# Ring attention on Trainium2: the weighted sum of a step, issued in two halves of its columns with one score piece between them

**Profiler page.** One profiled execution on the slowest core, in us unless ns is written; L12 is line 12 of the kernel. 1 busy time (PEld: TensorE's weight loads), 2 busy tenths in 40 slices (PEclk: granted clock), 3 DMA queues, 4 the chain that ended last, 5 costly groups with the idle time before them and its releaser, 6 DMA issues.

```text
span 3374.7 us, 46707 instructions
## 1 busy us (share of the span) xinstructions
PE 2950.0 (87%) x16728; PEld 1315.7 (39%) x16728; DVE 2407.9 (71%) x4819; ACT 1733.6 (51%) x2366; POOL 403.7 (12%) x583
## 2 busy tenths in 40 slices
PE   3799999799993788559999989999649999999995
PEld 1334444366661222223444435666422333333324
DVE  6888888255555999688888844555648888888874
ACT  1266666533224888324666663332134777777772
POOL 2011111100000233211111110000000000000001
PEclk8699999899996899778999999999867999999997
DMA  4310110000000000140111000000060111111001
GB/s 107 93 28 19 28 28 10 1 1 0 0 1 11 0 1 1 28 127 27 28 28 28 19 1 1 0 0 1 17 157 26 29 34 34 32 27 26 19 6 30
DMA packets 65389, 88.52 MB, mean 26 GB/s; under 512 B 11448, under 2 KB 41784, under 8 KB 64440
## 3 DMA queue, kind: packets, MB, share of 16 engines
q1 hardware_dynamic: 65192, 85.93, 10.3%
HBM read 59.94 MB, written 22.54 MB: 24 GB/s over the span
## 4 chain that ended last, share of the span: by engine, by line
PE 46%; DVE 6%; issue 3%; ACT 2%; SPq 2%; DMA 1%; POOL 1%; DVEq 0%; POOLq 0%; ACTq 0%
PE psum L553 11%; PE psum L678 11%; PE psum L658 10%; PE psum L854 6%; PE psum L843 3%; DVE m_max L575 1%; ACT e_t L772 1%; PE psum L549 1%; PE psum L687 1%; SPq L495 1%; DMA k_dram<-k_parts 1%; DVE q_stack L1376 1%; PE psum L269 1%; PE psum L1025 1%; DVE h_tok L237 1%
## 5 line engine op out<-in xcount | busy, mean ns | idle before, releaser
L575 DVE TENSOR_REDUCE m_max<-psum 128x4 f32<-128x512 f32 (+4 forms) x2304 | 1389.7, 654 | 260.8 <-PE psum L553 248.8
L772 ACT ACTIVATE e_t<-psum 128x1024 f32<-128x1024 f32 (+3 forms) x1280 | 1077.1, 893 | 538.2 <-PE psum L658 534.8
L553 PE MATMUL psum<-k_stack,q_stack 96*128 96x512 bf16 (+3 forms) x3328 | 812.6, 320 | 10.7 <-DVE m_max L575 6.4
L658 PE MATMUL psum<-q_stack,k_stack 120*128 120x512 bf16 (+4 forms) x2560 | 661.7, 349 | 5.8 <-ACT e_t L772 3.5
L678 PE MATMUL psum<-e_t,v_all 128*9 128x512 f32 (+3 forms) x5120 | 589.2, 532 | 12.4 <-POOL e_t L795 10.9
L553 PEld LDWEIGHTS psum<-k_stack,q_stack 96*128 96x128 bf16 x3328 | 269.2, 99 | 643.4 <-DVE m_max L575 408.3
L854 PE MATMUL psum<-h_t,k_stack 128*128 128x512 f32 x1024 | 465.3, 598 | 7.9 <-DVE e_t L942 7.9
L983 ACT ACTIVATE e_t<-psum 128x512 f32<-128x512 f32 x256 | 152.0, 597 | 496.6 <-PE psum L854 496.5
L942 DVE TENSOR_TENSOR e_t<-e_t,psum 128x512 f32<-128x512 f32 x256 | 175.1, 686 | 288.4 <-ACT e_t L983 286.8
L658 PEld LDWEIGHTS psum<-q_stack,k_stack 97*128 97x128 bf16 (+1 forms) x2560 | 232.1, 98 | 214.2 <-ACT e_t L772 37.7
L795 POOL TENSOR_SCALAR_AFFINE_SELECT e_t<-e_t 128x512 f32<-128x512 f32 x256 | 162.4, 634 | 925.6 <-ACT e_t L772 925.6
(11 more groups left out here) (176 smaller groups left out, 2103.4 us busy)
## 6 DMA issues: line engine op xcount, KB each, us to landing
q_stack<-q_dram SPq DMA_DIRECT2D x144, 192.0 KB
q_dram<-q_parts SPq DMA_DIRECT2D x120, 128.0 KB, 2.4
k_stack<-k_dram SPq DMA_DIRECT2D x48, 192.0 KB
k_stack<-k_dram SPq DMA_DIRECT2D x96, 48.0 KB
k_stack<-in_w SPq DMA_DIRECT2D x2, 2048.0 KB, 8.5
k_dram<-k_parts SPq DMA_DIRECT2D x24, 128.0 KB
q_stack<-m_t SPq DMA_DIRECT2D x128, 24.0 KB
q_stack<-in_zero_rows SPq DMA_DIRECT2D x3, 768.0 KB
```

The lines of the kernel that those rows point to most:

```text
L553: ins = pe.matmul(psum[:, bank, o0:o0 + w], q_stack[0:SROWS, head, q0:q0 + P], k_stack[0:SROWS, k_head, k0:k0 + w], start=not diagonal, st ...
L575: dve.tensor_reduce(dst, src, AX.X, ALU.max).then_inc(score_free, 1)
L658: ins = pe.matmul(psum[:, 3 + 2 * p + j, off:CH], k_stack[0:rows, k_head, kt * P:(kt + 1) * P], q_stack[0:rows, head, q0:(h + 1) * CH], st ...
L772: act.activation(e_t[:, k % 2, 2 * p:2 * p + 2, off:CH], psum[:, 3 + 2 * p:5 + 2 * p, off:CH], ACT.Exp).then_inc(e_ready, 1)
```

**Timings so far.**

| what | value |
|---|---|
| median of 3 runs | 3378.0 us (3376.75 to 3378.2) |
| profiled execution | 3376.43 us, span 3374.7 us |
| mean granted TensorE clock | 0.924 |
| PE (TensorE matmul) busy | 2950.0 us, 87% |
| DVE (VectorE) busy | 2407.9 us, 71% |
| ACT (ScalarE) busy | 1733.6 us, 51% |
| L553, row-major score pieces, all layers | 812.6 us |
| L658, transposed scores, all layers | 661.7 us |
| L678, weighted sums, all layers | 589.2 us |

**Task.**

```python
def step(carry, kv):
    num, den = carry
    k_blk, v_blk = kv
    s_blk = jnp.einsum('bhqd,bhkd->bhqk', q, k_blk) * scale
    m = jnp.max(s_blk, axis=-1, keepdims=True)
    e = jnp.exp(s_blk - m)
    num = num + jnp.einsum('bhqk,bhkd->bhqd', e, v_blk)
    den = den + jnp.sum(e, axis=-1, keepdims=True)
    return ((num, den), None)
...
(num, den), _ = jax.lax.scan(step, init, (kb, vb))
return num / den
...
x = x + 0.5 * _L0_ffn_ref(...)          # causal attention and experts
x = x + _L0_attn_ref(...)               # state space scan
x = x + 0.5 * _L0_ffn_ref(...)
x = x + 0.5 * _L1_ffn_ref(...)
x = x + _L1_attn_ref(_layernorm(x, axis=-1), L1_attn_w_q, L1_attn_w_k, L1_attn_w_v, L1_attn_w_o)   # ring attention
x = x + 0.5 * _L1_ffn_ref(...)
```

**Modification.** In the ring attention, `weigh` is called twice for a step, first on columns 0 to 255 and then on 256 to 511, with the first of the pieces of the third part between the two calls. The first and the last step of a unit keep the weighted sum whole, and so does the causal attention. Where no pieces are left, the two halves stand directly behind each other. The signal that the weighted sum is done goes out behind the second half. Bank plan and order of the pieces stay the same.

```diff
-            def weigh(pe, u, k):
+            def weigh(pe, u, k, c0=0, c1=CH):
+
                 b, g, _ = unit(u)
                 h, kt, off, diag = span(u, k)
...
                 for s in range(HPG):
                     head = g if causal else HPG * g + s
                     v0 = b * v_seq + kt * v_stride + head * (HD + 1)
-                    ins = pe.matmul(psum[32 * s:32 * s + HD + 1, PV, off:CH], v_flat[:, v0:v0 + HD + 1],
-                                    e_t[:, k % 2, s, off:CH], start=kt == 0,
+                    cols = slice(max(off, c0), c1)
+                    ins = pe.matmul(psum[32 * s:32 * s + HD + 1, PV, cols], v_flat[:, v0:v0 + HD + 1],
+                                    e_t[:, k % 2, s, cols], start=kt == 0,
                                     stop=k == NK - 1 or causal and k == K0 - 1)
-                ins.then_inc(pv_done, 1)
+                if c1 == CH:
+                    ins.then_inc(pv_done, 1)
...
+                        n0, n1 = done_by[u, k, 2]
+                        between = 0 if causal else min(1, n1 - n0)
                         if k or u:
-                            weigh(pe, *((u, k - 1) if k else (u - 1, NK - 1)))
-                        for n in range(*done_by[u, k, 2]):
+                            of = (u, k - 1) if k else (u - 1, NK - 1)
+                            if causal or of[1] in (0, NK - 1):
+                                between = 0
+                                weigh(pe, *of)
+                            else:
+                                weigh(pe, *of, 0, CH // 2)
+                                for n in range(n0, n0 + between):
+                                    score_pe(pe, n)
+                                weigh(pe, *of, CH // 2, CH)
+                        else:
+                            between = 0
+                        for n in range(n0 + between, n1):
                             score_pe(pe, n)
```

**After the run.** The edit cost 1.2% of the run time.

| | before | after |
|---|---|---|
| median | 3377.38 us (4 runs) | 3418.86 us (4 runs, 3418.07 to 3419.64) |
| ratio | | 1.0124, 95% interval 1.0108 to 1.014 |
| span of the profiled execution | 3374.7 us | 3417.1 us |
| PE / DVE / ACT busy | 2950.0 / 2407.9 / 1733.6 us | 2975.2 / 2441.9 / 1734.1 us |

The kernel became 41.5 us slower. The same stretch of windows as in the earlier trace rows, now of the changed kernel: TensorE is still busy without a gap at a granted clock of 1.00, but ScalarE's work in 50 us falls from 35.54 to 33.70 us. Fewer steps fit in the same time. (Columns: busy time and instructions of PE, PEld, DVE, ACT, POOL, then clock, DMA share, GB/s.)

What follows compares the result with a forecast made beforehand. The prediction took TensorE to bound the ring attention: 0.21 us in each of about 182 split steps, 38 us, plus 1 us for the last ten, on 3378 us gave about 3417 us, range 3398 to 3430 us.

Steps and rivals of the forecast that it cites:

- TensorE is the limit there: Ring attention: TensorE busy all 50 us of a window, VectorE 43.86 us, ScalarE 35.54 us; VectorE idles 0.33 us for TensorE.
- The forecast's other side: Ring attention: earlier piece feeds VectorE, idleness shrinks some 0.15 us a split step, about 3350 us; faster by over 0.2%: chance 0.05.
- A part of the sum does not shrink with its columns: Weighted sum: about 0.12 us of each sum is fixed, so two halves take 1.10 us against 0.98 us whole.
- The piece in the middle takes 0.31 us: Piece between the halves: takes 0.31 us, as the piece ahead of the sum does, 0.09 us more than elsewhere.
- the 0.22 us of the last piece: Score pieces elsewhere in a step: about 0.22 us apart, from 0.44 us for two.
- The forecast 0.21 us a step: Each split step on TensorE's path: 0.12 us fixed part plus 0.09 us entry of the middle piece.
- The last ten steps, with no pieces left, add 0.1 us each: Split steps with no pieces left: the last ten add perhaps 0.1 us each, 1 us.

**Why the prediction was right.**

**Main cause.** The change is 41.5 us slower (3377.38 to 3418.86 us) because TensorE, which sets the pace of the ring attention, changes once more in each of 182 steps from the float32 matmuls in strips (9 columns of weights, four heads side by side) to a matmul over the full width and back. Each such pair of passages costs 41.5 / 182 = 0.23 us. With the two halves back to back and the score pieces behind them the kernel took 3379.69 us, a ratio of 1.0005 (0.9995 to 1.0014) to the kernel before: without the extra passage the loss is gone, though the number of matmuls is that of the change. With three parts and two pieces between them it took 3460.81 us, 83 us over the kernel before: twice the passages, twice the loss.

**"TensorE is the limit there" held.** It was busy for all 50 us of a window, VectorE for 43.86 us. Moving one piece ahead of the undivided sum, by 0.98 us, left the kernel at 3376.67 us, a ratio of 0.9998 (0.9988 to 1.0007). The forecast's other side, about 3350 us by a better fed VectorE, did not come: VectorE's 0.33 us of waiting in a step was a result of TensorE's pace, not a cause of it.

**"A part of the sum does not shrink with its columns" held, at the predicted size of 0.12 us.** It was read from a causal step with 256 columns, 0.55 us against 0.98 us for 512. The halves in the changed kernel take 0.55 us each, parts of 128 columns (in the kernel with three parts) 0.34 us. The fixed part belongs to leaving the strips and not to the call: halves back to back take 0.98 us together.

**"The piece in the middle takes 0.31 us", 0.09 us more than a piece elsewhere, was 0.01 us short**, and so were the 0.22 us of the last piece: 0.32 and 0.23 us. The forecast 0.21 us a step was 0.23 us. That is the larger of two small misses, 182 times 0.02 us or 3 to 4 us.

**"The last ten steps, with no pieces left, add 0.1 us each" was wrong.** They add nothing that shows: two halves without a piece between them take 0.98 us at the end of the ring attention, as the whole sum did there. The step failed because it priced the halving, while the price is that of the passage. Its 1 us offset a part of the first miss; 3417 us was forecast and 3418.86 us measured.

**What a passage is.** The trace shows that the loads of weights get no head start across it: within the full width a load stands about 0.21 us ahead of its matmul, across a passage the two start within 0.01 us of each other. A change of number type is not the cause. In the kernel before, two bf16 pieces take 0.44 us in front of full-width float32 transposes as in front of bf16 scores, and the float32 weights are loaded 0.22 us ahead. With an added float32 matmul of 64 columns between the halves the kernel took 3465.9 us where that matmul was 128 columns of weights wide, and 3395.4 us where it was 9 wide in one strip. From the half to the wide one it was 0.55 us, as to a bf16 piece; to the narrow one 0.44 us. How the rest of the 70 us between the two kernels divides into the way back and the wide matmul's own time was not measured. The Trainium skill, page "TensorEngine Tiling (Array Packing)", section "Key Properties", says: "Changing tiling mode (not just tile) drains the TensorE". If the four strips are one such mode and the full width another, the traces agree: sixteen matmul records in the four strips take 0.98 us, no more than eight of twice the columns, and only the change to the full width and back costs, 0.23 us a pair. Whether these 0.23 us are loads of weights without a head start (on the way out a bf16 load of 96 ns, on the way in loads of 9 float32 columns that last 88 ns each and start almost together), a drain that the loads must wait for, or both, no run here separates.

**What to carry to other kernels.**

Where TensorE sets the pace, count how often its stream of matmuls changes between narrow strips and the full width, and price each pair from a trace (here 0.23 us), by the distance between starts; splitting a block of strip matmuls is free (ratio 1.0005) as long as nothing of full width comes between. Interleaving in order to feed another engine pays only if that engine's waits come back to the one that sets the pace: here a piece that reached VectorE 0.98 us earlier changed nothing (ratio 0.9998). A step with fewer columns elsewhere in the same trace gives the fixed part of a block, but look whether that part belongs to the block or to its borders before multiplying.

**What the runs showed of the hardware that was not expected.**

A float32 matmul over the full width is a dear thing to put between strips: added there with only 64 columns it cost 0.49 us a step, its own work included, more than twice the 0.23 us that a 512-column bf16 piece cost by being moved there. It has two weight loads of 188 ns on average, and the first of them begins only with the matmul itself.

VectorE's busy time grew by 33.5 us (1389.7 to 1423.2 us at the maxima) with the same 2304 reductions at nearly the same mean duration (654 and 657 ns). Four in a row took 2.48 us in the kernel before, a start every 0.60 us, though each record lasts longer: alone one takes 0.69 us. In the changed kernel they stand alone or 0.65 us apart more often, and overlap less. A rise of an engine's busy time need not be more work, nor a fall of its idle time more work done: with a piece moved ahead of the whole sum VectorE was idle 10.3 us less in a window of 400 us (39.6 instead of 49.9 us) and busy 10.9 us more, for 550 reductions instead of 549.
